# Two changes in one kernel of six layers: a convolution whose weight passes and outward product lie between its ranks, and a later attention's keys and values made in an earlier stage

### What does this kernel compute?

```python
x = x + _L0_xattn_ref(_layernorm(x), ctx_1024, ctx_1024, ...)     # 16 heads, 8192 context rows
x = x + _L0_attn_ref(_layernorm(x), ...)                          # the convolution below
x = x + _L0_ffn_ref(_layernorm(x), ...)
x = x + _L1_xattn_ref(_layernorm(x), ctx_1024, ctx_1024, ...)     # causal: sees the first 512 context rows
x = x + _L1_attn_ref(_layernorm(x), ...)
x = x + _L1_ffn_ref(_layernorm(x), ...)

# _L0_attn_ref, per head h with k = 3, 3, 7, 7, 11, 11, 21, 21 taps and rank 4
c = x_h @ Wc[h]
dyn = einsum('bnr,rk,rd->bnkd', c, A[h, :, :k], V[h])
K_hat = alpha * dyn + (1.0 - alpha) * base[h, :k]
o_h = einsum('bnkd,bnkd->bnd', K_hat, windows(x_h, k))
return concat @ W_out.T + b_out

# _L1_xattn_ref
q = query @ Wq.T + bq;  k = key @ Wk.T + bk;  v = value @ Wv.T + bv
```

### What does the change do?

In the convolution the rounding and cutting passes of both ternary weights are dealt out to the steps, fewer base taps are added ahead of the steps and more within them, the output bias is added by a matmul rather than on GpSimd, and the outward product of a finished tile runs between the ranks of a later one. The second cross attention's keys and values are made by a seventeenth round of the first layer's context loop, with that layer's projection code and the other weights, stored to DRAM, and loaded again in the second cross attention, which projects queries alone. Three quarters of the values are made after the transposes that begin the mixing stage.

```diff
 def context_maxima(nc, I, keep, block):
         def _(sp):                       # SyncE
-            for c in range(CHUNKS):
+            for c in range(CHUNKS + 1):
...
+                if c == CHUNKS - 1:
+                    sp.wait_ge(cut_lo, KT * (CHUNKS + 1))
+                    sp.dma_start(second_raw, rows(I["L1_xattn_Wk"])).then_inc(second_in, 16)
+                    sp.wait_ge(second_lo, KT)
+                    sp.dma_start(second_raw, rows(I["L1_xattn_Wv"])).then_inc(second_in, 16)
                 sp.wait_ge(v_n, KT * (c + 1))
                 sp.dma_start(Q.values...[c], v[c % 2]...).then_inc(v_stored[c % 2], 16)
         def _(pool):                     # GpSimd
+            for i, (w, last_read) in enumerate(((wk, k_full), (wv, v_full))):
+                pool.wait_ge(last_read, KT * CHUNKS)
+                pool.wait_ge(second_in, 16 * (i + 1))
+                for k in range(KT):
+                    nc.gpsimd.tensor_copy(w[0][:, k, :], second_raw[:, k, :]).then_inc(second_hi, 1)
+                    pool.wait_ge(second_hi, KT * i + k + 1)
+                    nc.gpsimd.tensor_tensor(w[1][:, k, :], second_raw[:, k, :], f32(w[0][:, k, :]), ALU.subtract).then_inc(second_lo, 1)
         def _(pe):                       # TensorE
+            def second_values(pe, t):
+                if t < 2:
+                    pe.wait_ge(k_lo_n, KT * CHUNKS + t + 3)
+                else:
+                    pe.wait_ge(v_n, KT * CHUNKS + t - 1)
+                pe.wait_ge(second_lo, 2 * KT)
+                keys, b = slice(P * t, P * t + P), ctx[CHUNKS % 2]
+                split_product(nc.tensor, bank[:, 6 + t % 2, :], ...).then_inc(v_full, 1)
             for c in range(CHUNKS + 1):
                 for m in range(KT):
-                    if c < CHUNKS:
-                        if m == 0:
-                            pe.wait_ge(cut_lo, KT * (c + 1))
+                    if m == 0:
+                        pe.wait_ge(cut_lo, KT * (c + 1))
+                        if c == CHUNKS:
+                            pe.wait_ge(second_lo, KT)
...
                 if c == CHUNKS:
+                    second_values(pe, 0)
                     continue
 def context_mixing(nc, I, keep, block):
             for t in range(KT):
                 ins = nc.tensor.transpose(bank[:, 0, t * P:(t + 1) * P], mx[:, t, :], ident[:])
             ins.then_inc(maxima_full, 1)
+            for t in range(1, KT):
+                Q.second_values(pe, t)
             pe.wait_ge(chained, 1)
 def dynamic_convolution(nc, I, keep):
+        FIRST_TAPS = [(1, tap) for tap in range(3, TAPS[1])] + [(2, tap) for tap in range(TAPS[2])]
+        widest = [(KT - 1, tap) for tap in range(TAPS[KT - 1])]
+        BESIDE = [widest[i + (i + 1) // 2:][:2 - i % 2] for i in range(KT * RANK)]
         def _(act):                      # ScalarE
-            for i in range(w1.PIECES + 1):
-                if i < w1.PIECES:
-                    w1.round(act, i)
-                if i >= 1:
-                    w1.cut(act, i - 1)
+            def weights(n):
+                if n in (0, 1, 3, 5):
+                    w1.round(act, (n + 1) // 2)
+                elif n < 2 * w1.PIECES:
+                    w1.cut(act, n // 2 - 1 if n < 7 else w1.PIECES - 1)
+                else:
+                    w2.magnitudes(act, n - 2 * w1.PIECES, c.aside[:])
+            weights(0)
+            weights(1)
             for i in range(KT * RANK):
                 nc.scalar.copy(ys[:, i % 2, :], ps_a[:, i % 2, :]).then_inc(y_read, 1)
...
+                if i + 2 < 3 * w1.PIECES:
+                    weights(i + 2)
             high_part(KT - 1)
+            for i in range(w2.PIECES):
+                w2.round(act, i)
         def _(dve):                      # VectorE, in each of the 16 steps
-                if i < len(LATER_TAPS):
-                    base_tap(n, *LATER_TAPS[i])
+                for t, tap in BESIDE[i]:
+                    base_tap(n, t, tap)
         def _(pe):                       # TensorE
+            for t in range(KT):
+                nc.tensor.matmul(outs[t], keep["ones"][0:1, :], b_out[:], start=True, stop=False)
             for i in range(KT * RANK):
...
+                if i in (2 * RANK, 3 * RANK):
+                    outward(i // RANK - 2)
-            outward_product(nc, pe, at, w[1], at_lo, w_lo, [ps_a[:, t, :] for t in range(KT)], out_full)
+            outward(KT - 2)
+            outward(KT - 1)
 def attention_layer(nc, I, keep, cfg):
-    names = "kvq" if cfg.cross else "kqv"
+    names = "q" if cfg.cross else "kqv"
         def _(sp):                       # SyncE
+                if cfg.cross:
+                    keys = made_ahead.keys[:, :, :, CTX:]
+                    sp.dma_start(f32(k_hi[:, :, 0:TOK]), keys[0].rearrange("g p c -> p g c")).then_inc(keys_in, 16)
+                    for g in range(GROUPS):
+                        sp.dma_start(v[:, :, P * g:P * g + P], made_ahead.values[g, CHUNKS]...).then_inc(values_in, 16)
+                    for j in range(HPG):
+                        for b, part in enumerate((0, 1, 0)):
+                            sp.dma_start(f32(ks[DH * b:DH * b + DH, :, j, :]), keys[part, :, DH * j:DH * j + DH, :]...).then_inc(stacked, 16)
```

More of the change, by code:

```diff
@@ L142 @@
 SPAN = 2
+UNDER_MIX = KT * HALF + KT * KT * P + KT
 BATCH = 2
@@ L163, in __init__ @@
         self.mxc = s.sb("mxc", [P, KT, HEADS, CHUNKS], F32)
-        self.keys = nc.dram_tensor("ctx_keys", (2, HEADS // HPG, P, CTX), F32).ap()
-        self.values = nc.dram_tensor("ctx_values", (HEADS // HPG, CHUNKS, P, KT * P), F32).ap()
+        self.keys = nc.dram_tensor("ctx_keys", (2, HEADS // HPG, P, CTX + CHUNK), F32).ap()
+        self.values = nc.dram_tensor("ctx_values", (HEADS // HPG, CHUNKS + 1, P, KT * P), F32).ap()
         self.bank = s.stack.enter_context(nc.psum_tensor(f"{s.tag}_bank", [P, 8, 512], F32))
@@ L296, in _ @@
             after(sp, prepared)
-            for c in range(CHUNKS):
-                if c + 1 < CHUNKS:
+            sp.dma_start(bias_k[:], I["L1_xattn_bk"]).then_inc(bias_in, 16)
+            for c in range(CHUNKS + 1):
+                if c < CHUNKS:
+                    first = CHUNK * (c + 1) % CTX
                     for piece in range(2):
@@ L301, in _ @@
                         sp.dma_start(ctx_raw[:, piece], rows(I["ctxT"])[:, HALF_TILES * piece:HALF_TILES * (piece + 1),
-                                                                       CHUNK * (c + 1):CHUNK * (c + 2)]).then_inc(ctx_in[piece], 16)
+                                                                       first:first + CHUNK]).then_inc(ctx_in[piece], 16)
                 for part, made in ((0, k_hi_n), (1, k_lo_n)):
@@ L323, in _ @@
                     excess(before[2 * m:2 * m + 1])
+                    act.wait_ge(k_full, KT * c + m + 1)
+                    if c >= 2 and m == 0:
+                        act.wait_ge(k_stored[c % 2], 32 * (c // 2))
+                        act.wait_ge(max_read, 2 * PAIRS * (c - 1))
                     if c < CHUNKS:
[L325 to L329, removed]
                         nc.scalar.copy(k_cut[c % 2][0][:, m, 0:CHUNK], bank[:, 6 + m % 2, :]).then_inc(k_hi_n, 1)
+                    else:
+                        act.wait_ge(bias_in, 16)
+                        nc.scalar.activation(k_cut[c % 2][0][:, m, 0:CHUNK], bank[:, 6 + m % 2, :], ACT.Identity,
+                                             bias=bias_k[:, m:m + 1]).then_inc(k_hi_n, 1)
                     excess(before[2 * m + 1:2 * m + 2])
-                if c == CHUNKS:
-                    continue
                 if c == 0:
@@ L348, in _ @@
                 for k in range(KT):
[L349 to L357, removed]
+                    if c >= 1 and k == 0:
+                        pool.wait_ge(v_full, KT * c)
+                    raw_k, b = ctx_raw[:, k // HALF_TILES, k % HALF_TILES, :], ctx[(c + 1) % 2]
+                    pool.wait_ge(ctx_in[k // HALF_TILES], 16 * (c + 2))
+                    nc.gpsimd.tensor_copy(b[0][:, k, :], raw_k).then_inc(cut_hi, 1)
+                    pool.wait_ge(cut_hi, KT * (c + 1) + k + 1)
+                    nc.gpsimd.tensor_tensor(b[1][:, k, :], raw_k, f32(b[0][:, k, :]), ALU.subtract).then_inc(cut_lo, 1)
                     keys = f32(k_cut[c % 2][0][:, k, 0:CHUNK])
@@ L379, in _ @@
                         maxima(*quad)
-                    if c < CHUNKS:
[L381 to L385, removed]
+                    if c == 1 and m == 0:
+                        after(dve, prepared)
+                    dve.wait_ge(k_hi_n, KT * c + m + 1)
+                    if c >= 2 and m == 0:
+                        dve.wait_ge(k_stored[c % 2], 32 * (c // 2))
+                    if c < CHUNKS:
                         nc.vector.tensor_tensor(k_cut[c % 2][1][:, m, :], bank[:, 6 + m % 2, :], f32(k_cut[c % 2][0][:, m, 0:CHUNK]),
                                                 ALU.subtract).then_inc(k_lo_n, 1)
```

(157 more changed lines are left out.)

83 lines of the change are left out of this document (41 added, 42 removed).

### What does the profiler show before the change?

The page is one execution under the profiler, slowest core; times in us unless marked ns, Lnnn a source line. Parts: engine busy times, 40 slices in busy tenths (PEclk is TensorE's granted clock), DMA queues, the critical chain, the costliest instruction groups (busy, mean ns, idle before and its releaser), DMA issues. The chain is left out here.

```text
span 1744.0 us, 23878 instructions
## 1 busy us (share of the span) xinstructions
PE 1561.5 (90%) x8238; PEld 908.4 (52%) x8240; DVE 1320.7 (76%) x3128; ACT 1157.2 (66%) x2168; POOL 261.4 (15%) x268
## 2 busy tenths in 40 slices
PE   6799999999999699999999999976884879688798
PEld 5466666666665344444444444454561635544676
DVE  3477777777777699999999999967776584496532
ACT  3466666666666599999999999847473424575431
POOL 3332332432420100000000000041001410410000
PEclk9899999999999699999999999978986959889998
DMA  5443343343342555555555555172001440450320
GB/s 170 144 145 113 130 145 115 127 145 116 127 145 97 133 129 121 127 129 128 125 123 126 134 127 122 31 257 97 2 1 55 121 105 1 126 130 1 121 97 24
DMA packets 103692, 192.27 MB, mean 110 GB/s; under 512 B 9108, under 2 KB 13236, under 8 KB 103060
## 3 DMA queue, kind: packets, MB, share of 16 engines
q1 hardware_dynamic: 103572, 190.75, 38.1%
HBM read 123.38 MB, written 51.42 MB: 100 GB/s over the span
## 5 line engine op out<-in xcount | busy, mean ns | idle before, releaser
L526 ACT ACTIVATE mix_probs<-l0x_bank 128x512 f32<-128x512 f32 x1024 | 509.2, 629 | 26.5 <-PE l0x_bank L587 26.5
L371 DVE CUSTOM_DVE_ANT_0 cm_above<-l0x_bank,cm_above 128x256 f32<-128x256 f32 x1024 | 372.7, 420 | 127.2 <-ACT cm_above L318 126.7
L560 DVE TENSOR_TENSOR mix_psums<-mix_psums,mix_probs 128x2048 f32<-128x2048 f32 x192 | 440.1, 2292 | 21.0 <-ACT mix_probs L526 1.3
L318 ACT ACTIVATE cm_above<-l0x_bank 128x512 f32<-128x512 f32 x512 | 280.1, 601 | 126.6 <-PE l0x_bank L403 126.1
L587 PE MATMUL l0x_bank<-l0x_qs,mix_ks 98*128 98x512 f32 x1024 | 282.4, 418 | 8.8 <-DMA l0x_qs<-mix_nm 8.6
L587 PEld LDWEIGHTS l0x_bank<-l0x_qs,mix_ks 98*128 98x128 f32 x1024 | 183.8, 189 | 174.1 <-ACT mix_probs L526 82.4
L606 PE MATMUL l0x_bank<-mix_probs,mix_v 128*32 128x512 f32 x2048 | 247.0, 600 | 0.0
L41 PE MATMUL l0x_bank<-cm_wv,cm_ctx 128*128 128x512 f32 x768 | 214.3, 414 | 0.0
L41 PE MATMUL l0x_bank<-cm_ctx,cm_wk 128*128 128x512 f32 x768 | 210.4, 410 | 1.4 <-DVE prep_q_lo L272 1.4
L41 PEld LDWEIGHTS l0x_bank<-cm_wv,cm_ctx 128*128 128x128 f32 x768 | 135.5, 189 | 54.8 <-issue 31.4
L41 PEld LDWEIGHTS l0x_bank<-cm_ctx,cm_wk 128*128 128x128 f32 x768 | 134.8, 188 | 54.5 <-issue 31.2
(11 more groups left out here) (343 smaller groups left out, 1799.6 us busy)
## 6 DMA issues: line engine op xcount, KB each, us to landing
mix_ks<-ctx_keys SPq DMA_DIRECT2D x192, 256.0 KB, 4.1
ctx_keys<-cm_k_cut SPq DMA_DIRECT2D x32, 1024.0 KB, 4.4
cm_ctx_raw<-ctxT SPq DMA_DIRECT2D x32, 512.0 KB, 6.8
ctx_values<-cm_v SPq DMA_DIRECT2D x16, 1024.0 KB, 5.3
mix_v<-ctx_values SPq DMA_DIRECT2D x64, 256.0 KB, 2.6
w_raw<-L_ffn_w SPq DMA_DIRECT2D x8, 1024.0 KB, 10.3
gu_raw<-L_ffn_w_gate SPq DMA_DIRECT2D x3, 1024.0 KB, 5.2
gu_raw<-L_ffn_w_up SPq DMA_DIRECT2D x3, 1024.0 KB, 5.3
```

Of the source, the lines that this page charges most:

```text
L318: nc.scalar.activation(above[n % MX_SLOTS][:], bank[:, b:b + 2, HALF:], ACT.Relu).then_inc(max_cut, 1)
L371: nc.vector.tensor_tensor_reduce(out=rest, in0=bank[:, b + j, 0:HALF], in1=rest, scale=1.0, scalar=-FAR, op0=ALU.add, op1=ALU.max, accum_o ...
L526: nc.scalar.activation(probs[n % NPROBS][:, j, t, :], bank[:, i % RING, :], ACT.Exp, scale=SCALE).then_inc(ring_read, 1)
L560: nc.vector.tensor_tensor(total[:], total[:], p[:, :, t, :], ALU.add).then_inc(tile_added, 1)
```

### How fast was the old version?

| | |
|---|---|
| time, median of 3 (range) | 1745.63 us (1745.18 to 1746.77) |
| the profiled execution: time, span | 1745.77 us, 1744.0 us |
| TensorE matmul busy | 1561.5 us (90%) |
| VectorE busy | 1320.7 us (76%) |
| ScalarE busy | 1157.2 us (66%) |
| GpSimd busy | 261.4 us (15%) |

### What was predicted before the run?

The prediction took three places of one serial chain, each ending in a wait, as what counts: -8.5 (convolution) - 26.2 (second cross attention) + 12.5 (seam) = -22.2 us, giving 1723.5 us, 1712 to 1735 in 8 of 10 cases.

### Did it help?

Run time went down by 0.83%.

The changed kernel took 1733.32 us (median of 6, 1731.46 to 1735.77) against 1746.85 us (1745.18 to 1754.47) of the kernel before: a ratio of 0.9917, 95% interval 0.9899 to 0.9935. The profiled execution's span is 1729.8 us, 14.2 less than before.

What follows compares the result with a forecast made beforehand.

Steps and rivals of the forecast that it cites:

- the second cross attention: Second cross attention: with keys and values gone, queries take the keys' place and cold start, 28.1 - 1.9 = 26.2 us saved.
- the convolution: Convolution stage: earlier start of the steps, outward product half done inside the loop, later next root; sum 8.5 us saved.
- the seam: Between context rounds and mixing stage: added matmuls and the wait to store values make the first score about 12.5 us later.
- the longer tail of maxima: Seam, after the last value copy: 60 matmuls at about 0.24 us among the maxima stretch the tail by about 4 us.
- the values' store: Seam: 36 matmuls, 8.6 us, follow the transposes; SyncE awaits their copies before first loads and maxima rows (4.44 us).
- such a late weight: Seam: weight loads and GpSimd cuts reach TensorE late, seam costs 30 us, only 20 saved in attention, about 1752; slower 0.05.
- cold start: Second cross attention: queries in the keys' place take 13.33 us against 11.44, 1.9 off the saving.
- a start ten us earlier: Convolution: ScalarE's weight cutting is spread over the steps, so VectorE's loop can start about ten us earlier.
- added steps: Convolution loop on VectorE: seven more taps move into it, about 5 us more to do.
- bias matmuls: Convolution: four bias matmuls ahead of the loop cost about 1.5 us.
- the outward product: Convolution: the product, 11.50 us after the loop, is half done inside it, 5.7 us saved.
- the next root: ScalarE, next layer: the second weight's four rounding passes behind the loop hold up the root by about 2 us.

### Why was the prediction right in direction and too large in size?

The direction was right and the time, 1733.3 us, lay in the range; the gain was forecast as 22.2 us, and 14.2 were measured between the two traces (13.5 between the medians). The main cause of the outcome: 37.3 us were won, in the second cross attention (30.0) and the convolution (7.3), and the seam between the context rounds and the mixing stage took back 24.5, twice the 12.5 that had been counted (another 1.4 were won in small steps elsewhere). That the time stayed in the range, 1712 to 1735, was in part luck: the 12.0 us by which the seam cost more were partly offset by 3.8 that the second cross attention gave beyond its forecast and by the 1.4; without these two it would have been about 1738.5.

- **The seam, the term that was mis-sized.** The prediction said that the first score would come "about 12.5 us later", 4 from the longer tail of maxima and the rest from SyncE, which waits for the values' store. The mechanism was right, and both terms were too small. The tail grew by 10.3 us, since TensorE waited 4.0 us for GpSimd's cuts of the second key weight and ran the next product slowly (2.90 us against 1.66); the prediction had such a late weight only as a rival. With that weight's load moved ahead of two 1 MB stores on SyncE the wait was gone, the transposes came 5.1 us earlier and the kernel took 1726.20 us; the 5.2 us of tail that are left are near the 4 counted. And from the transposes to the first score it took 14.2 us more, not 8.5: the mixing stage's first loads (3.1 us of issue) stand ahead of the rows of maxima as well as the store, and the landing of these rows took 4.7 us, where it had taken 1.3. With the value store moved behind the rows, and nothing else, the first score came 13.0 us earlier and the kernel took 1718.99 us.
- **The second cross attention.** Forecast 26.2, measured 30.0. The prediction let the queries take the keys' place with its cold start. They started 1.9 us sooner after the stage's first load, and took 11.44 us and not 13.33: the transposes of the tokens stand just ahead of them now, 1.5 us before, and had the slow start instead (3.68 us at a mean granted clock of 0.50), where the keys had followed 17 us of idle TensorE.
- **The convolution.** Forecast 8.5, measured 7.3 with both changes; with the convolution's change alone the kernel was 5.8 us faster (3.7 to 7.7). The 8.5 holds a slip: a start ten us earlier, less 5 of added steps and 1.5 of bias matmuls, is 3.5 and not the 4.8 that was written, and with 5.7 for the outward product and 2 for the next root the terms give 7.2, close to what was measured. Each was near its term as well: the steps started 9.2 us earlier with the bias matmuls in it (8.5 by the terms, although these matmuls took 4.4 us and not 1.5); the longer steps and the shorter end cancelled (48.7 us from the first product to the end, before 48.6); the rounding on ScalarE held the next root back by 1.8.
- **Do the parts add up?** By the times they do not. Alone, the convolution gave a ratio of 0.9967 and the seventeenth round 0.9991 (0.9978 to 1.0004), together 0.9917: 5.8 and 1.6 us against 14.5, a gap of 7.1 that the intervals close only at their far ends (at most 11.5 in sum, at least 11.4 together). The traces put most of it in code that no part changes. From the second cross attention's first maxima to the end it takes 349.6 us in the kernel before and 349.0 to 349.1 in the three kernels that have both parts, but 352.9 with the convolution alone and 352.4 with the round alone; in the same 50 us of this stretch TensorE's mean granted clock was 0.93 in the first four, and 0.83 and 0.86 in these two, and TensorE, as long busy in all (40.7 us), got through 176 matmuls in the first four and 164 and 171 in these. The round alone lost 3.0 us more in the unchanged convolution, where in 9 us the mean granted clock was 0.62 and not 1.00. Between the profiled executions the gap is 9.7 us (3.7 and 0.8 alone, 14.2 together): 6.7 of it lie in the stretch behind the maxima and 3.0 in the convolution, both beside a lower clock. Why it falls on the two kernels with one part stays open, and with one trace of each so does whether it always does.

What the three numbers say together: of the 24.5 us at the seam, 13.0 are the store's place on SyncE and about 5 the weight's, each shown by a run that moves it alone; no run moves both. The rest, about 6, stands beside the added matmuls and was not taken apart.

### What carries over to other kernels?

When work moves to an earlier stage, write down what its last transfer waits for, and which transfers stand behind that wait on the same queue: here one store in program order held back rows that were ready 11.2 us before. Free matmul slots are not enough; an operand's load has to be issued before bulk stores if the next stage asks for it soon. And a stage that loses its first products loses their slow start only if something else takes it: here the transposes ahead of the queries did, and the queries ran at the upper clock level.

### What did the hardware show that was not expected?

Eight small transfers behind a 1 MB store and four loads landed 4.7 us after the last issue, in two kernels (609.29 to 614.01, 602.61 to 607.32); in the kernel before, where four loads but no store were issued just ahead and the last of these 2.7 us before, 1.3; with the store moved behind them, at most 2.3. The Trainium skill, "DMA: Bandwidth & Descriptors", "Queues, rings and completion order", says that each DMA engine takes the descriptors of a ring in order, which agrees with these two numbers; no run here had the rows behind the store without the loads. The same page, "Issuing engines are not separate DMA queues", says that issuing from several engines "will only save the time on the sequencer it takes to initiate the DMA". Here more than that stood ahead: a semaphore wait to 601.1 and then 3.7 us of issue held rows that were ready at 593.6 back to 604.85, 11.2 us; no run here issued from another engine.

The same eight matmuls of the unchanged convolution took TensorE 3.68 us in the execution of the kernel before and 5.65 in that of the kernel with the seventeenth round alone, at a mean granted clock of 1.00 (the upper level, 2.4 GHz) and 0.62 (partly at the lower, 1.2 GHz). What TensorE did just before was the same work in both. The Trainium skill, "TensorE: Matmul & The Clock Gate", "Part 1: The HAM clock gate", says that the number of slow matmuls varies from run to run of one kernel. These traces are of two kernels; they agree that the same work can run at either level, and do not show the same kernel twice.
